# Experts on 23 blocks of 256 gathered tokens instead of on all tokens, and softmax sums divided out at the accumulator

**Trace summary.** The page is one execution under the profiler, slowest core; times in us unless marked ns, Lnnn a source line. Parts: engine busy times, 40 slices in busy tenths (PEclk is TensorE's granted clock), DMA queues, the critical chain, the costliest instruction groups (busy, mean ns, idle before and its releaser), DMA issues.

```text
span 649.9 us, 11207 instructions
## 1 busy us (share of the span) xinstructions
PE 623.6 (96%) x3704; PEld 549.0 (84%) x3704; DVE 484.6 (75%) x906; ACT 421.2 (65%) x956; POOL 478.3 (74%) x396
## 2 busy tenths in 40 slices
PE   6899999999999999999999999999999999999986
PEld 6577888898989888898988989889888988889875
DVE  6668587886887768786778868877787867787665
ACT  4856786666767667666766667676666667666631
POOL 3585879777896868868697778968788686975642
PEclk9999999999999999999999999999999999999989
DMA  7320101002010111101111020100211000000001
GB/s 259 138 97 1 58 26 66 33 1 66 18 66 32 34 49 66 33 2 50 33 66 33 2 66 17 66 33 5 79 52 46 1 2 18 1 0 2 1 1 66
DMA packets 23192, 27.31 MB, mean 42 GB/s; under 512 B 1888, under 2 KB 16736, under 8 KB 23136
## 3 DMA queue, kind: packets, MB, share of 16 engines
q1 hardware_dynamic: 23136, 26.60, 12.1%
HBM read 25.55 MB, written 1.05 MB: 41 GB/s over the span
## 4 chain that ended last, share of the span: by engine, by line
PE 79%; DVE 8%; issue 5%; ACT 4%; POOL 1%; DMA 1%; SPq 0%; POOLq 0%; DVEq 0%; ACTq 0%
PE part_ps L519 12%; PE h_ps L615 12%; PE h_ps L617 11%; PE h_ps L616 11%; PE y_ps L642 6%; PE wo_ps L586 6%; PE h_ps L642 6%; PE o_ps L573 6%; PE s_ps L534 2%; PE s_ps L533 2%; PE s_ps L532 2%; PE pt_ps L559 2%; DVE unit_sb L1118 1%; DVE rot L1059 1%; DVE acc L1136 1%
## 5 line engine op out<-in xcount | busy, mean ns | idle before, releaser
L1118 DVE SCALAR_TENSOR_TENSOR unit_sb<-unit_sb,h_ps 128x512 f32<-128x512 f32 x128 | 87.6, 684 | 98.6 <-ACT unit_sb L833 98.6
L1272 POOL TENSOR_TENSOR h_lo<-unit_sb,h_hi 128x512 fp32r<-128x512 f32 x64 | 90.9, 1420 | 45.0 <-ACT h_hi L840 45.0
L840 ACT CAST h_hi<-unit_sb 128x512 fp32r<-128x512 f32 x128 | 79.7, 622 | 55.9 <-DVE unit_sb L1118 54.4
L615 PE MATMUL h_ps<-h_hi,w_hi 128*128 128x512 f32 x256 | 101.2, 396 | 2.5 <-POOL w_lo L1224 2.5
L1264 POOL TENSOR_TENSOR pt_lo<-pt,pt_hi 128x512 fp32r<-128x512 f32 (+1 forms) x62 | 79.7, 1285 | 30.2 <-ACT pt_hi L812 30.2
L803 ACT ACTIVATE st<-st,low 128x128 f32<-128x128 f32 x128 | 50.4, 396 | 78.4 <-DVE low L1049 78.4
L616 PE MATMUL h_ps<-h_lo,w_hi 128*128 128x512 f32 x256 | 100.2, 391 | 0.0
L617 PE MATMUL h_ps<-h_hi,w_lo 128*128 128x512 f32 x256 | 100.1, 391 | 0.0
L833 ACT ACTIVATE unit_sb<-h_ps 128x512 f32<-128x512 f32 x128 | 76.1, 595 | 36.5 <-PE h_ps L617 34.9
L1224 POOL TENSOR_TENSOR w_lo<-w_raw,w_hi 128x512 fp32r<-128x512 f32 x64 | 92.5, 1460 | 1.4 <-ACT w_hi L722 0.9
L1239 POOL TENSOR_TENSOR rot_sin<-swapped,sin_sb 128x512 f32<-128x512 f32 x48 | 62.7, 1307 | 39.5 <-ACT swapped L769 39.5
(11 more groups left out here) (157 smaller groups left out, 1909.0 us busy)
## 6 DMA issues: line engine op xcount, KB each, us to landing
w_raw<-in_L_ffn_w SPq DMA_DIRECT2D x16, 512.0 KB, 3.3
w_raw<-in_L_ffn_w SPq DMA_DIRECT2D x8, 1024.0 KB, 4.9
wa_raw<-in_L_attn_W_pack SPq DMA_DIRECT2D x16, 128.0 KB, 2.4
wa_raw<-in_L_attn_W_pack SPq DMA_DIRECT2D x8, 256.0 KB, 2.6
wo_raw<-in_L_attn_W_o SPq DMA_DIRECT2D x8, 256.0 KB, 2.6
acc<-in_L_attn_hidden SPq DMA_DIRECT2D x4, 256.0 KB, 3.4
out<-acc SPq DMA_DIRECT2D x8, 128.0 KB, 1.8
cos_sb<-in_cos SPq DMA_DIRECT2D x1, 512.0 KB, 5.6
```

Source lines behind the costliest of these rows:

```text
L615: nc.tensor.matmul(o, w_hi[:, k, cols], x_hi[:, k, toks], start=k == 0, stop=False)
L840: nc.scalar.copy(halves_of(layer)[0][:, c, :], unit_sb[:, c % 2, :]).then_inc(hhi_done, 1)
L1118: nc.vector.scalar_tensor_tensor(unit_sb[:, c % 2, :], unit_sb[:, c % 2, :], 1.0, h_ps[c % 2][:, :], ALU.add, ALU.mult).then_inc(silu_done, 1)
L1272: nc.gpsimd.tensor_tensor(lo[:, c, :], unit_sb[:, c % 2, :], hi[:, c, :].bitcast(F32), ALU.subtract).then_inc(hlo_done[0], 1)
```

**Timings so far.**

| | before |
|---|---|
| time, median of 3 runs | 650.72 us (650.62 to 654.35) |
| the profiled execution: its time, its span | 652.58 us, 649.9 us |
| PE busy, matmuls | 623.6 us (96%), 3704 |
| PE weight loads | 549.0 us (84%) |
| DVE / ACT / POOL busy | 484.6 (75%) / 421.2 (65%) / 478.3 us (74%) |
| DMA | 27.31 MB, mean 42 GB/s |
| chain that ended last | PE 79%, DVE 8%, issue 5%, ACT 4% |

**Computes.**

```python
def attention(xn):                      # x: (1024, 256)
    qkv = xn @ W_pack                   # rope on q and k, a two-tap convolution on k and v
    scores = einsum('bqhd,bkhd->bhqk', q, k) / sqrt(128)
    probs = softmax(where(0 <= i - j < 128, scores, lowest))
    return einsum('bhqk,bkhd->bqhd', probs, v).reshape(b, s, 2048) @ W_o

def experts(xn):                        # 8 experts, top 4
    top_p, top_i = top_k(softmax(xn @ router_w), 4)
    gates = scatter(top_i, top_p / sum(top_p))                 # (1024, 8), four of them not 0
    h1 = silu(einsum('th,ehi->eti', xn, w1))                   # 256 -> 512
    h2 = silu(einsum('eti,eij->etj', h1, w2))                  # 512 -> 512
    return einsum('eth,te->th', einsum('etj,ejh->eth', h2, w3), gates)   # 512 -> 256

out = x + attention(layernorm(x)) + experts(layernorm(x))
```

**Patch.** Each token now goes only to its four experts. The gates' ranks are turned into row numbers (`rank_kept`, `count_kept`, `place_tokens`), and 32 indirect DMAs (three per step) scatter the normalised rows to a table in DRAM, cleared before, of 23 blocks of 256 rows. The first eight blocks belong to one expert each (static); the other fifteen to the expert that a value in `block_expert` names (dynamic). A block takes two steps, from step 13 on: its rows are loaded, transposed on PE and split; the two hidden layers run on 256 columns, two chunks side by side in a PSUM bank; the output rows go through `y_sb` to DRAM. In the static blocks ACT and POOL split the weights and the low halves are stored to DRAM; for the dynamic blocks POOL loads the high halves with a converting DMA from the weights, and SP the stored low halves. From the step after the last block on, 32 indirect DMAs gather each token's four output rows, and `combine` adds them with their gates to `acc`. Row counts are data, but all 23 blocks always run.

In the attention the probabilities are no longer divided by their sum on POOL (`normalise` goes); the two heads' output projections go to separate halves of `wo_ps`, and DVE multiplies each by its reciprocal sum as it adds it to `acc`, in two instructions instead of one.

```diff
 LN_EPS = 1e-5
+SLOTS = 256
+STATIC = EXPERTS
+DYNAMIC = TOP_K * TOKENS // SLOTS - 1
+BLOCKS = STATIC + DYNAMIC
+FIRST = 13
+SCATTERS = 3
+GATHERS = 4
...
+        def step_no(g, i):
+            return TILES * g + i - FIRST
+        def stage(g, i):
+            j, part = divmod(step_no(g, i), 2)
+            return (j, part) if 0 <= j < BLOCKS else (None, None)
         def mixture(g, i):
-            e, half = (g, 1) if i < TILES // 2 else (g + 1, 0)
-            quarter = i % 4
-            if is_number(g) and g == KV_HEADS - 1 and i >= 2:
-                tile = LAST_OUTPUTS.get(i)
-                return [None, None, tile and ("y", EXPERTS - 1, tile), None]
-            if quarter < 2 and expert_exists(e):
-                return [("h", 2, e, half, 2 * quarter), None, ("h", 2, e, half, 2 * quarter + 1), None]
-            if quarter == 2:
-                e, half = (e, 1) if half == 0 else (e + 1, 0)
-                if expert_exists(e):
-                    return [("h", 1, e, half, c) for c in range(IC)]
-            if quarter == 3 and expert_exists(e):
-                return [("y", e, half * (TILES // 2) + t) for t in range(TILES // 2)]
-            return [None] * 4
...
+            j, part = stage(g, i)
+            if step_no(g, i) == -1:
+                return [None, None, ("x", 0), None]
+            if j is None:
+                return [None] * 4
+            if part == 0:
+                ahead = ("x", j + 1) if j + 1 < BLOCKS else None
+                return [("h", 1, j, 0), ("h", 1, j, 1), ahead, ("h", 2, j, 0)]
+            return [("h", 2, j, 1), None, None, ("y", j)]
...
+        def low_on_pool(unit):
+            return unit[2] >= STATIC and unit[3] == 0
+        def gathers(g, i):
+            n = step_no(g, i) - 2 * BLOCKS - 1
+            return range(max(0, n * GATHERS), min(TILES * TOP_K, (n + 1) * GATHERS)) if n >= 0 else range(0)
+        def combines(g, i):
+            return gathers(*step_before(g, i))
...
+        def splits_soon(g, i):
+            n = step_no(g, i)
+            if n % 2:
+                e = (n + 1) // 2
+                return [("w1", e, k) for k in range(KC)] if 0 <= e < STATIC else []
+            e = n // 2
+            return [("w2", e, k) for k in (2, 3)] if 0 <= e < STATIC else []
+        def splits_late(g, i):
+            n = step_no(g, i)
+            if n % 2:
+                e = (n + 1) // 2
+                return [("w2", e, k) for k in (0, 1)] if 0 <= e < STATIC else []
+            e = n // 2
+            return [("w3", e, k) for k in range(2)] if 0 <= e < STATIC else []
...
+            def load_low(kind, j):
+                d = j - STATIC
+                if d not in expert_at:
+                    wait(sp, placed, 1)
+                    expert_at[d] = sp.value_load(block_expert[0:1, d:d + 1], min_val=0, max_val=EXPERTS - 1)
+                e = expert_at[d]
+                if kind == "w1":
+                    wait(sp, w1lo_stored, 16 * STATIC)
+                    wait(sp, h_mm, 4 * (j - 1) + 2)
+                    src = w1lo_d[bass.ds(e, 1)].rearrange("a p n -> p (a n)")
+                    sp.dma_start(w1_lo[:, :, :].rearrange("p k i -> p (k i)").bitcast(F32), src).then_inc(w1lo_in, 16)
+                elif kind == "w2":
...
+            def load_rows(j):
+                if j == 0:
+                    sp.wait_ge(scattered, 16 * TILES * TOP_K)
+                wait(sp, xs_mm, j)
+                src = xs_d[j * SLOTS:(j + 1) * SLOTS, :].rearrange("(s p) h -> p s h", p=P)
+                sp.dma_start(rows[:, :, :], src).then_inc(rows_in, 16)
...
+                j, part = stage(g, i)
+                if part == 0:
+                    if j < STATIC:
+                        store_low("w1", j)
+                        if j + 1 < STATIC:
+                            load_raw("w1", j + 1)
+                        store_low("w2", j)
+                        if j + 1 < STATIC:
+                            load_raw("w2", j + 1)
+                    else:
+                        load_low("w3", j)
+                if part == 1:
+                    if j + 2 < BLOCKS:
+                        load_rows(j + 2)
+                    if j < STATIC:
+                        store_low("w3", j)
+                        if j + 1 < STATIC:
+                            load_raw("w3", j + 1)
+                    if STATIC <= j + 1 < BLOCKS:
+                        load_low("w1", j + 1)
+                        load_low("w2", j + 1)
+            steps(sp, step)
             for t in range(TILES):
                 sp.wait_ge(acc_done, UNITS - TILES + t + 1)
+                sp.wait_ge(combined, TOP_K * (t + 1))
...
+                terms = ((ot_hi, wo_hi), (ot_hi, wo_lo), (ot_lo, wo_hi))
+                for h in range(GROUP):
+                    for n, (a, b) in enumerate(terms):
+                        last = nc.tensor.matmul(wo_ps[:, h * HIDDEN:(h + 1) * HIDDEN], a[:, i % 2, h * P:(h + 1) * P],
+                                                b[:, h, :], start=n == 0, stop=n == len(terms) - 1)
...
+                wait(pe, y_copied, j - 1)
+                if j == 0:
+                    wait(pe, placed, 1)
+                for k in range(KC):
+                    for s in range(2):
+                        last = nc.tensor.transpose(y_ps[:, k * SLOTS + s * P:k * SLOTS + (s + 1) * P],
+                                                   rows[:, s, k * P:(k + 1) * P], ident[:, :])
+                last.then_inc(xs_mm, 1)
             def hidden(unit):
-                _, layer, e, half, c = unit
+                _, layer, j, c = unit
...
-                if layer == 2 and c < 2:
-                    wait(pe, y_done, TILES * e + TILES // 2 * (half - 1) + c + 2)
+                d = j - STATIC
                 if layer == 1:
-                    pe.wait_ge(xlo_done, KC * (half + 1))
-                    if c == 0 and half == 0:
-                        wait(pe, w1lo_done, KC * e + KC)
+                    if c == 0:
+                        wait(pe, xslo_done, j + 1)
+                        if d < 0:
+                            wait(pe, w1lo_done, KC * (j + 1))
...
+                    if c == 0 and d >= 0:
+                        wait(pe, w2hi_in, 16 * (d + 1))
+                        wait(pe, w2lo_in, 16 * (d + 1))
                     chunks, w_hi, w_lo = IC, w2_hi, w2_lo
-                    x_hi, x_lo, toks = h1_hi, h1_lo, slice(0, HALF)
-                for k in range(chunks):
-                    if layer == 2 and c == 0 and half == 0:
-                        wait(pe, w2lo_done, IC * e + k + 1)
...
+                        cols = slice(k % 2 * SLOTS, (k % 2 + 1) * SLOTS)
+                        return h1_hi[:, k // 2, cols], h1_lo[:, k // 2, cols]
+                for m in range(2):
+                    o = h_ps[c][:, m * SLOTS:(m + 1) * SLOTS]
+                    chunk = slice((2 * c + m) * P, (2 * c + m + 1) * P)
+                    for k in range(chunks):
+                        if layer == 2 and c == 0 and m == 0:
+                            if k % 2 == 0:
+                                wait(pe, hlo_done[k // 2], 2 * j + 1)
+                            if d < 0:
+                                wait(pe, w2lo_done, IC * j + k + 1)
+                        hi, lo = moving(k)
+                        nc.tensor.matmul(o, w_hi[:, k, chunk], hi, start=k == 0, stop=False)
+                        nc.tensor.matmul(o, w_hi[:, k, chunk], lo, start=False, stop=False)
+                        last = nc.tensor.matmul(o, w_lo[:, k, chunk], hi, start=False, stop=k == chunks - 1)
                 last.then_inc(h_mm, 1)
...
+            def output(j):
+                d = j - STATIC
+                wait(pe, xslo_done, min(BLOCKS, j + 2))
+                wait(pe, y_copied, j)
+                if d < 0:
+                    wait(pe, w3lo_done, 2 * (j + 1))
                 else:
-                    first = 4 * IC * e + 2 * IC * (tile * P // HALF)
-                    last_chunk = is_number(e) and e == EXPERTS - 1 and tile >= TILES // 2
-                    wait(pe, silu_done, first + (2 if last_chunk else 3) * IC - 2 + t)
-                toks = slice(t * P, (t + 1) * P)
-                terms = [(a, b, k) for k in range(IC) for a, b in ((h2_hi, w3_hi), (h2_hi, w3_lo), (h2_lo, w3_hi))]
-                for n, (a, b, k) in enumerate(terms):
-                    last = nc.tensor.matmul(y_banks[t][:, 0:HIDDEN], a[:, k, toks], b[:, k, :],
-                                            start=n == 0, stop=n == len(terms) - 1)
+                    wait(pe, w3hi_in, 16 * (d + 1))
+                    wait(pe, w3lo_in, 16 * (d + 1))
+                for s in range(2):
+                    o = y_ps[:, s * HIDDEN:(s + 1) * HIDDEN]
+                    for k in range(IC):
+                        if s == 0 and k % 2 == 0:
+                            wait(pe, hlo_done[k // 2], 2 * j + 2)
```

(185 more changed lines are left out.)

340 lines of the change are left out of this document (204 added, 136 removed).

**Forecast.** TensorE, busy 96% of the span, was taken to bound the kernel. The sum was 651 - 80 (TensorE work saved) + 35 (idle) + 12 (placing) + 23 (block waits) = 641 us, 8 times in 10 between 600 and 690 us.

**After the run.** Change in run time: +14.5%.

The changed kernel takes 747.36 us (743.36 to 749.63, 4 runs) against 652.03 us for the kernel before beside it: a ratio of 1.145, with a 95% interval of 1.139 to 1.152. The forecast was 641 us, within 600 to 690.

A forecast was written before the change was run, and what follows sets the result against it.

The forecast's parts named there:

- about 80 us less of TensorE: Whole kernel: expert work of about 355 us on TensorE becomes 263 us of block matmuls plus about 12 us of transposes.
- the prices: Mid-kernel TensorE: a 512-column matmul starts 0.23 us after the one before, a 256-column one 0.12 us.
- Dividing by the softmax sums at the accumulator: Attention: removing the normalisation takes 46 us from GpSimd, an engine that doesn't bound; no gain in the sum.
- 35 us of idle time in steps that hold attention alone: About 18 steps outside the blocks: 6 us each with 4 us of TensorE work, so 35 us idle.
- 12 us for placing the tokens: Before attention starts: some thirty dependent VectorE instructions add about 12 us.
- 23 us for the waits inside the blocks: The 23 blocks: static splits and the chain between half-as-long layers cost about 1 us per block, 23 us.
- attention-only steps of 6 us: Steps without blocks: 6 us each, with projections and with scatters or gathers issued by GpSimd.
- a share of about 1 us per block: Blocks: waits from static weight splits and the chain between layers together cost about 1 us per block.
- the 4.6 us: Old kernel's end: attention-only steps took 4.6 us each, the starting point for the 6 us put on the new ones.
- The near tie: Eight static blocks: GpSimd's splits and attention work take 19.5 us against TensorE's 20, so waits appear.
- The chain of tanh, silu, high and low half: Between a block's half-as-long layers: chain estimated at 3 to 4 us, in the term of about 1 us per block.
- The slower case: Dynamic fetches, static splits and end gathers each cost 2 us more per block or step: about 690 us.

**Why the prediction was wrong.**

**The main cause.** The work that brings tokens and weights to the blocks stretches every stage. It has four pieces: the 32 scatters, the 32 gathers, the weights fetched again for the fifteen dynamic blocks, and the weight splits of the eight static blocks, which are no more than before but now crowd into sixteen steps. With all four left out (the first block's splits stayed) the kernel took 649.1 us instead of 747.4 us, beside 652.6 us for the kernel before: those 98 us are the whole slowdown. One at a time they gave 24, 30, 31 and 25 us, so no single one is the cause.

**What was right.** The new blocks need about 80 us less of TensorE, an estimate from counts and distances (355 us of expert matmuls against 275 with the transposes), and the prices hold: at the full clock a 256-column matmul still starts 0.11 to 0.12 us after the last. Dividing by the softmax sums at the accumulator does nothing of weight: alone in the kernel before it took 655.9 against 653.3 us. And most of those 80 us were forecast to be lost again: 35 us of idle time in steps that hold attention alone, 12 us for placing the tokens and 23 us for the waits inside the blocks, so that 10 us were to be gained. With all four pieces of service work gone, 3.5 us were gained. TensorE was then idle for 60.1 us more than in the kernel before, where those three terms add up to 70: 37.1 us of it up to step 13, 18.5 in the 46 steps of the blocks, 4.5 at the end.

**The step that failed: the service work was priced at next to nothing.** The sum let scatters and gathers ride in attention-only steps of 6 us, gave the splits a share of about 1 us per block, and had no term for the fetches. The stages of the changed kernel, against those of the kernel without the four pieces, are longer by 21.0 us up to step 13 (scatters), 21.2 us in the static blocks (splits), 31.1 us in the dynamic blocks (fetches) and 27.1 us at the end (gathers). That turned a forecast gain of 10 us into a loss of 95.

**Scatters.** Without them the attention-only steps take 6.10 us, with them 7.74 us. So the 6 us, which were meant to cover the scatters, held only without them; that they fit then is in part luck, as the 4.6 us they were raised from came from the old kernel's last steps, which have no projections. Three issues of 1.27 us each are 3.8 us of GpSimd per step, on an engine that has 4.2 us of attention work in each of these steps. Over ten such steps GpSimd was busy for 66.1 of 77.4 us; its average of 74% in the kernel before hid that. The Trainium skill's page "DMA: Bandwidth & Descriptors" (section "SWDGE vs HWDGE vs iDMA") says that for a DMA issued from GpSimd one of GpSimd's own cores computes the descriptors; the trace agrees in that an indirect DMA stands as 0.96 us of work on GpSimd, with 0.30 us before the next.

**Gathers.** They can start only when the last block's rows are stored. They start 1.25 us apart, so 32 of them need 40 us, and 27 us of that show: without the gathers the end took 33.7 instead of 60.8 us.

**Splits.** The static blocks were put at 21 us and took 23.5. The near tie was seen (19.5 us of GpSimd work beside 20 us of TensorE), but it was priced at no more than 1 us. TensorE, VectorE, ScalarE and GpSimd are each busy for 17 to 20.5 us per block there, and without the splits the blocks took 20.8 us. That four queues this full wait for one another is the likely reading; it was not traced wait by wait. The chain of tanh, silu, high and low half inside a block had been put at 1 us and was sized about right, as the blocks without splits or fetches took 20.8 and 20.4 us for 20 us of matmuls.

**Fetches.** They were named as the way to the slower side and priced at nothing in the sum. They cost 2.1 us per block, 31 us in all. Only 21 us of it show as TensorE's wait for a transfer; the other 10 us were not traced to one wait.

**The slower case.** The prediction said that 2 us more per block or step for fetches, splits and gathers would end at 690 us. With 23 blocks and the eight steps that issue gathers that makes 703 us; 690 leaves the gathers out, and neither adds anything for the scatters. It named the right mechanisms, scatters apart, and gave them too little weight.

**What the missing filler does.** In the first thirteen steps and the lead-in the old kernel's expert matmuls filled the time in which attention waits for its own chain; TensorE was idle for 11.6 us in 188.5. Without that filler the attention steps need 6.1 us each even with no scatter, with TensorE busy for 4.6 us of that (45.8 us in 61.0), and while VectorE places the tokens TensorE waits for 10.6 us in one piece. So with all four pieces gone TensorE is busy here for 90.4 instead of 176.9 us, but the stage is only 49 us shorter, 139 us with 49 us idle. The expert work moves to 46 steps in which TensorE was already busy for 428 of 435 us, and these take 473 us even without fetches and splits.

**What stays open.** The changed kernel's profiled execution is 100 us longer than that of the kernel without the four pieces: 67 us of it are idle time of TensorE, and 33 us are longer busy time for the same matmuls, at a mean granted clock of 0.91 against 0.96. Up to step 13 it is 12 us (102.7 against 90.4 us), at 0.79 against 0.87, where the kernel before had 1.00. The clock is low where TensorE has gaps; how much of each piece's cost goes through the clock was not separated. Nor was it separated how much of the splits' cost is GpSimd's and how much ScalarE's.

**What to carry to other kernels.**

Skipping work by routing needs service work (placing, scatter, gather, weights again), and it has to be priced in the stage where it runs, on the engine that issues it: an average load of 74% says nothing of a stage where three more issues per step go to that engine. When an engine is full because one stream of work fills the waits of another, the filler costs less than its busy time. Before counting a saving, ask which stretch loses its filler, and how long the other stream takes there alone. And where four engines each have nearly a block's length of work per block, the block can get longer than the longest of them: here 23.5 us, where it was 20.8 us with GpSimd and ScalarE relieved.

**What the runs showed of the hardware.**

- An indirect DMA of 128 rows of 1 KB held GpSimd for 0.94 to 0.96 us in the median, and one could follow another every 1.25 to 1.27 us. A scatter landed 2.4 us and a gather 2.8 us (medians) after issue, so the issue and not the transfer set the pace.
- The granted clock of TensorE fell with thin work. Its mean was 0.57 between 40 and 60 us, when VectorE placed the tokens and TensorE was busy for 8.75 of 20 us, and 0.50 in the last 26.6 us (4.03 us busy). The second is the lower of its two levels, 1.2 GHz, and the first is near it. In the stages of the blocks it was 0.96 to 1.00. The Trainium skill's page "TensorE: Matmul & The Clock Gate" (section "What's actually happening") names these two levels; the trace agrees.
- The same VectorE subtraction of 128x512 from two SBUF tiles (`h_lo`) took 673 ns at best, 826 in the median and 1704 at most. In the static blocks its mean was 1158 ns (37.06 us for 32), and 1056 ns with the weight splits left out (33.79 us for 32). In both kernels those with no GpSimd instruction beside them (10 and 19 of 32) took 670 to 690 ns each, and those with one took about 820 to 1700 ns. The Trainium skill's page "GPSIMD Engine Reference" (section "Key points") says that GpSimd shares its SBUF interfaces with VectorE and contends with VectorE instructions that have two SBUF inputs; the trace agrees.
